# A six-layer local transformer: value and output weights multiplied per layer, probabilities normalised before the product with the values, four sequences under way

### What does this kernel compute?

```
def local_attention(q, k, v):              # windows of w = 32 tokens, nw = 4
    bk2, bv2 = (look(bk), look(bv))        # each window sees itself and the one before
    sim = jnp.einsum('bhwie,bhwje->bhwij', bq, bk2) * QK_SCALE
    sim = jnp.where(mask, -jnp.finfo(sim.dtype).max, sim)
    attn = jax.nn.softmax(sim, -1)
    out = jnp.einsum('bhwij,bhwje->bhwie', attn, bv2)
    return out.reshape(b, h, n, d)

def attn_layer(x, Wqkv, qs, ksc, Wo):
    q, k, v = jnp.split(x @ Wqkv, 3, -1)   # 128 -> 3 * 1024
    q, k, v = (sh(q), sh(k), sh(v))        # to heads
    q = l2norm(q) * qs
    k = l2norm(k) * ksc
    q = q * cos * scale + rotate_half(q) * sin * scale
    k = k * cos * inv + rotate_half(k) * sin * inv
    out = local_attention(q, k, v)
    return out.transpose(0, 2, 1, 3).reshape(b, n, INNER) @ Wo   # 1024 -> 128

def ffn_layer(x, g, bln, W1, b1, W2, b2):  # x with half of its features shifted by a token
    xn = (x - mu) / jnp.sqrt(var + 1e-05) * g + bln
    a, gate = jnp.split(xn @ W1 + b1, 2, -1)        # 2 * 341
    return a * jax.nn.gelu(gate, approximate=False) @ W2 + b2
```

### Which lines change?

- The products of value and output weights are formed on PE once per layer and head (`values_outputs`), 16 products of 64 rows for a layer, copied to SBUF by ACT. The values of a head then have 128 columns and are already in output space: four products with 512 columns for each half of the tokens where there were two.
- The product of probabilities and values adds up all heads in one PSUM bank, with 32 matmuls (128 rows, 32 columns of weights, 128 columns moving) for the 64 before. The transposes of the outputs and the projection are gone, and so are VectorE's division and ScalarE's two copies.
- So the probabilities are normalised ahead of their transposes: VectorE adds them up and inverts, and GpSimd multiplies (`probabilities`), two passes over 128x512 for a unit.
- `stages` has four units, a to d, on each engine, and new orders; banks are given out anew. The DMA that puts the middle windows' values in place moves twice as much.

The core of the diff:

```diff
         lcol = [sb(f"lcol{p}", [D, 8]) for p in range(2)]
-        wqkv = [t[:, 0:3 * INNER] for t in lw]
-        o_ = 3 * INNER
-        wout = [t[:, o_:o_ + INNER].rearrange("p (c n) -> p c n", n=D) for t in lw]
-        o_ += INNER
+        wqk = [t[:, 0:2 * INNER] for t in lw]
+        o_ = 2 * INNER
+        wvo = [t[:, o_:o_ + 2 * INNER].rearrange("p (k c n) -> p k c n", k=2, n=D) for t in lw]
+        o_ += 2 * INNER
         wff1 = [t[:, o_:o_ + 2 * HID] for t in lw]
         o_ += 2 * HID
...
         QKT = [part(s, 4 * K2, K2) for s in bufs]
-        LV = [part(s, 5 * K2, LH * (LD + 1)).rearrange("p (t c e) -> p t c e", t=2, e=LD + 1) for s in bufs]
...
         ps = [banks[:, 4 * s:4 * s + 4, :] for s in range(G)]
-        lb_tokens, lb_qk, lb_qkT, lb_v = 0, (0, 7, 4, 2), (7, 6, 5, 7), (3, 6)
-        lb_scores, lb_probs, lb_pv = ((2, 3), (2, 3)), (1, 4), ((0, 1), (4, 5))
-        lb_outputs = (1, 4)
-        lb_project, lb_xnT, lb_up, lb_down = 6, 5, (3, 0), 1
+        lb_tokens, lb_qk, lb_qkT, lb_v = 7, (6, 2, 2, 4), (4, 0, 3, 6), (6, 7, 1, 5)
+        lb_scores, lb_probs = ((4, 5), (0, 1)), (0, 6)
...
+        def layer_unit(p, lp, n):
+            if n >= 0:
+                return (n % G, At(p, lp, n // G))
+            if p:
+                return (n % G, At(0, lp, IT + n // G))
...
+            def rounds(p, lp, lo, hi, last=True):
+                for n in range(lo, hi):
+                    four = (layer_unit(p, lp, n - k) for k in range(4))
+                    if fresh and not last:
+                        stages(*four, fresh=(1 - p, lp + p, n - lo))
+                    else:
+                        stages(*four)
             def layer(p, lp, last):
-                q, lq = 1 - p, lp + p
-                with engine.Fori(0, IT - 1) as pr:
-                    stages((0, At(p, lp, pr + 1)), (1, At(p, lp, pr)), (0, At(p, lp, pr)))
-                    stages((1, At(p, lp, pr + 1)), (0, At(p, lp, pr + 1)), (1, At(p, lp, pr)))
+                rounds(p, lp, 0, 4)
+                with engine.Fori(2, IT - 1) as pr:
+                    stages((0, At(p, lp, pr)), (1, At(p, lp, pr - 1)), (0, At(p, lp, pr - 1)), (1, At(p, lp, pr - 2)))
+                    stages((1, At(p, lp, pr)), (0, At(p, lp, pr)), (1, At(p, lp, pr - 1)), (0, At(p, lp, pr - 1)))
                 if prepare and not last:
-                    prepare(q, lq)
-                stages(None if last else (0, At(q, lq, 0)), (1, At(p, lp, IT - 1)), (0, At(p, lp, IT - 1)))
-                stages(None if last else (1, At(q, lq, 0)), None if last else (0, At(q, lq, 0)), (1, At(p, lp, IT - 1)))
+                    prepare(1 - p, lp + p)
+                rounds(p, lp, B - G, B, last)
             if prepare:
                 prepare(0, 0)
-            stages((0, At(0, 0, 0)), None, None)
-            stages((1, At(0, 0, 0)), (0, At(0, 0, 0)), None)
+            layer(0, 0, False)
             with engine.Fori(0, DEPTH // 2 - 1) as lp:
-                for p in range(2):
-                    layer(p, lp, False)
-            for p in range(2):
-                layer(p, DEPTH // 2 - 1, p == 1)
+                layer(1, lp, False)
+                layer(0, lp + 1, False)
+            layer(1, DEPTH // 2 - 1, True)
+            for n in range(B, B + 3):
+                stages(*(layer_unit(1, DEPTH // 2 - 1, n - k) if n - k < B else None for k in range(4)))
         block = ctx.enter_context(nc.Block())
...
+            def middle_values0(s, w):
+                sp.wait_ge(l_vg, nth(0, w.it, s, 4, 1))
                 for odd in range(2):
                     at = 64 * odd
-                    sp.dma_start(LVM[s][at:at + 32, :, :], LV[s][at:at + 32, 1, :, :]).then_inc(l_vm, 16)
-                    sp.dma_start(LVM[s][at + 32:at + 64, :, :], LV[s][at + 32:at + 64, 0, :, :]).then_inc(l_vm, 16)
-
-            def shifted_tokens(s, unit):
-
-                sp.wait_ge(l_y1, unit + 1)
+                    for lo, near in ((at, 1), (at + 32, 0)):
+                        sp.dma_start(VGM[s][lo:lo + 32, 0:4, :], VG[s][lo:lo + 32, near, 0:4, :]).then_inc(l_vm[s], 16)
+            def middle_values1(s, w, edge=False):
+                if edge:
+                    sp.wait_ge(l_vg, nth(0, w.it, s, 4, 3))
+                for odd in range(2):
+                    at = 64 * odd
+                    for lo, near in ((at, 1), (at + 32, 0)):
+                        sp.dma_start(VGM[s][lo:lo + 32, 4:8, :], VG[s][lo:lo + 32, near, 4:8, :]).then_inc(l_vm[s], 16)
+            def shifted_tokens(s, w):
+                sp.wait_ge(l_y1, nth(0, w.it, s))
                 sp.dma_start(ysh[s][1:S, D:D + 64], y1[s][0:S - 1, 64:D]).then_inc(l_sh_ps, 16)
...
             def values(s, w, j):
-                heads = wqkv[w.p][:, K2:K2 + INNER].rearrange("p (c k e) -> p c k e", k=2, e=LD)
+                if j == 0:
+                    pe.wait_ge(l_rb, nth(0, w.it, s, 4, 1))
+                if j == 1:
+                    pe.wait_ge(l_wvo, 4 * (w.l + 1))
+                near, pairs = j % 2, slice(4 * (j // 2), 4 * (j // 2) + 4)
                 for odd in range(2):
-                    last = nc.tensor.matmul(banks[64 * odd:64 * odd + 64, lb_v[j], :].rearrange("p (c e) -> p c e", e=LD),
-                                            xsT[s][:, 64 * j:64 * j + 64], heads[:, :, odd, :], start=True, stop=True)
-                last.then_inc(l_v_ps, 1)
+                    last = nc.tensor.matmul(banks[64 * odd:64 * odd + 64, lb_v[j], :].rearrange("p (c n) -> p c n", n=D),
+                                            xsT[s][:, 64 * near:64 * near + 64], wvo[w.p][:, odd, pairs, :], start=True, stop=True)
+                last.then_inc(l_vg_ps, 1)
...
-            def probs_values(s, w, m, near=None):
+            def probs_values(s, w, m):
                 if m == 0:
-                    pe.compute_val(nth(0, w.it, s, 2, 0))
-                    pe.compute_val(64 * nth(0, w.it, s))
-                    if near:
-                        pe.compute_val(nth(0, near[1].it, near[0], 4, 1))
-                    pe.wait_ge(w1_loaded, 144)
-                    if near:
-                        pe.wait_ge(l_rb, nth(0, near[1].it, near[0], 4, 1))
                     pe.wait_ge(l_pT, nth(0, w.it, s, 2, 0))
-                    pe.wait_ge(l_vm, 64 * nth(0, w.it, s))
+                    pe.wait_ge(l_vm[s], 128 * (w.it + 1))
                 if m == 1:
-                    pe.compute_val(nth(0, w.it, s, 2, 1))
-                    if not isinstance(nth(0, w.it, s) - 1, int) or nth(0, w.it, s) - 1 > 0:
-                        pe.compute_val(nth(0, w.it, s) - 1)
-                    pe.wait_ge(w1_loaded, 144)
                     pe.wait_ge(l_pT, nth(0, w.it, s, 2, 1))
-                    follow(pe, l_xnT, nth(0, w.it, s) - 1)
-                for c in range(4):
+                for c in range(4 * m, 4 * m + 4):
                     for n in range(4):
-                        for odd in range(2):
-                            rows, out_rows = slice(64 * odd, 64 * odd + 64), slice(32 * n, 32 * n + 32)
-                            at = (4 * m + c) * S + 32 * n
-                            v = LVM[s][rows, 4 * m + c, :] if n == 2 else LV[s][rows, n // 2, 4 * m + c, :]
-                            last = nc.tensor.matmul(banks[out_rows, lb_pv[m][odd], c * 65:(c + 1) * 65],
-                                                    LPT[s][rows, at:at + 32], v, start=True, stop=True)
-                last.then_inc(l_pv_ps, 1)
-
-            def outputs_T(s, w, j):
-                if j == 0:
-                    pe.wait_ge(l_o, nth(0, w.it, s, 2, 0))
-                if j == 1:
-                    pe.wait_ge(l_o, nth(0, w.it, s, 2, 1))
-                for c in range(4):
-                    last = nc.tensor.transpose(banks[:, lb_outputs[j], c * S:(c + 1) * S],
-                                               LO[s][:, (4 * j + c) * 128:(4 * j + c + 1) * 128], ident[:, :])
-                last.then_inc(l_oT_ps, 1)
-
-            def project(s, w, j):
-                if j == 0:
-                    pe.wait_ge(l_oT, nth(0, w.it, s, 2, 0))
-                if j == 1:
-                    pe.wait_ge(l_oT, nth(0, w.it, s, 2, 1))
-                for c in range(4 * j, 4 * j + 4):
-                    last = nc.tensor.matmul(banks[:, lb_project, 0:D], LOT[s][:, c, :], wout[w.p][:, c, :],
-                                            start=(c == 0), stop=(c == 7))
-                if j:
+                        at = c * S + 32 * n
+                        v = VGM[s][:, c, :] if n == 2 else VG[s][:, n // 2, c, :]
+                        last = nc.tensor.matmul(banks[32 * n:32 * n + 32, lb_att, 0:D], LPT[s][:, at:at + 32], v,
+                                                start=(c == 0), stop=(c == 7))
+                if m:
                     last.then_inc(l_att_ps, 1)
...
+            def values_outputs(p, lp, half, first=None, second=None):
+                l = 2 * lp + p
```

(207 more changed lines are left out.)

315 lines of the change are left out of this document (164 added, 151 removed).

### What did one profiled run look like?

How to read it: one execution, slowest core, us unless ns; L and a number is a source line. 1 busy time by engine, 2 the same in 40 slices (tenths; PEclk the granted TensorE clock), 3 DMA queues, 4 the chain that set the end, 5 groups by cost and what they waited for, 6 DMA issues and landing times.

```text
span 2571.8 us, 102951 instructions
## 1 busy us (share of the span) xinstructions
PE 2435.8 (95%) x40706; PEld 1871.8 (73%) x40706; DVE 1918.9 (75%) x4712; ACT 1786.1 (69%) x3866; POOL 1499.8 (58%) x1919
## 2 busy tenths in 40 slices
PE   8899999999999999999999999999799988999898
PEld 6656776677666676677677767766698977999667
DVE  6778888888878888888888888887456877555564
ACT  6678887888778887788788878887454367333465
POOL 5666777777766777777777777766332056000572
PEclk9999999999999999999999999999899999999999
DMA  3200000110001100110011000000002000000022
GB/s 97 65 16 19 19 18 17 32 35 26 22 21 35 36 23 18 35 35 23 22 32 34 27 22 21 14 18 19 4 5 88 1 5 5 1 0 1 13 79 83
DMA packets 68574, 69.81 MB, mean 27 GB/s; under 512 B 37386, under 2 KB 43221, under 8 KB 67797
## 3 DMA queue, kind: packets, MB, share of 16 engines
q1 hardware_dynamic: 68436, 67.93, 9.4%
HBM read 38.16 MB, written 1.05 MB: 15 GB/s over the span
## 4 chain that ended last, share of the span: by engine, by line
PE 48%; POOL 26%; issue 17%; DVE 4%; ACT 3%; DMA 1%; POOLq 1%; DVEq 1%; SPq 0%; ACTq 0%
POOL area L1698 11%; POOL area L1712 9%; PE ps L814 5%; PE ps L1043 3%; PE ps L1027 3%; PE ps L1028 3%; PE ps L837 3%; PE ps L926 3%; PE ps L942 2%; PE ps L830 2%; PE ps L906 2%; PE ps L760 2%; PE ps L878 1%; POOL area L1720 1%; PE ps L864 1%
## 5 line engine op out<-in xcount | busy, mean ns | idle before, releaser
L1212 ACT ACTIVATE area<-ps 128x512 f32<-128x512 f32 (+4 forms) x1520 | 792.0, 536 | 239.5 <-PE ps L830 68.7
L1698 POOL TENSOR_TENSOR area<-area 128x512 f32<-128x512 f32 x384 | 486.3, 1277 | 121.0 <-DVE area L2187 120.8
L1712 POOL TENSOR_TENSOR area<-area,rnq 128x512 f32<-128x512 f32 x384 | 393.0, 1045 | 99.4 <-ACT rnq L1368 99.3
L814 PE MATMUL ps<-lw,area 128*128 128x512 f32 x768 | 397.9, 621 | 1.1 <-ACT area L1212 1.1
L1720 POOL TENSOR_TENSOR area<-area,mx 128x512 f32<-128x512 f32 x192 | 200.6, 1045 | 263.5 <-DVE mx L2215 263.5
L2185 DVE TENSOR_TENSOR area<-ps,table 128x512 f32<-128x512 f32 x384 | 261.2, 680 | 4.5 <-ACT area L1335 4.5
L2187 DVE TENSOR_TENSOR area<-ps,table 128x512 f32<-128x512 f32 x384 | 260.8, 679 | 0.0
L2166 DVE TENSOR_REDUCE ssq<-area 128x8 f32<-128x512 f32 x384 | 251.0, 674 | 0.0
L830 PE MATMUL ps<-ident,area 128*128 128x128 f32 x1536 | 216.9, 274 | 3.1 <-POOL area L1712 2.8
L1335 ACT ACTIVATE area<-ps 128x512 f32<-128x512 f32 x384 | 214.6, 587 | 6.6 <-PE ps L814 6.6
L1458 ACT ACTIVATE area<-ps 128x256 f32<-128x256 f32 x208 | 79.2, 384 | 201.1 <-PE ps L1028 201.1
(11 more groups left out here) (298 smaller groups left out, 5559.1 us busy)
## 6 DMA issues: line engine op xcount, KB each, us to landing
lvm<-area SPq DMA_DIRECT2D x384, 65.0 KB
lw<-in_wqkv SPq DMA_DIRECT2D x36, 256.0 KB
area<-in_moe_w SPq DMA_DIRECT2D x24, 256.0 KB, 2.8
lw<-in_wout SPq DMA_DIRECT2D x12, 256.0 KB
area<-area SPq DMA_DIRECT2D x96, 31.8 KB
ctxT<-in_ctxT SPq DMA_DIRECT2D x64, 38.5 KB, 1.8
lw<-in_moe_w SPq DMA_DIRECT2D x8, 256.0 KB, 2.8
lw<-in_wff SPq DMA_DIRECT2D x6, 341.0 KB
```

What stands on the lines that cost most here:

```text
L814: nc.tensor.matmul(banks[:, lb_qk[j], :], xsT[s], wqkv[w.p][:, j * 512:(j + 1) * 512], start=True, stop=True).then_inc(l_qk_ps, 1)
L1212: return nc.scalar.activation(dst, src, ACT.Identity if kw else ACT.Copy, **kw)
L1698: pool.tensor_tensor(QR[s][:, cols], QR[s][:, cols], RA[s][:, cols], ALU.add).then_inc(l_rsum, 1)
L1712: pool.tensor_tensor(rows, rows, rnq[s][:, 8 * j:8 * j + 8, None].to_broadcast([S, 8, LD]), ALU.mult).then_inc(l_qkn, 1)
```

### How long did it take before?

| What | Value |
| --- | --- |
| Device time, median | 2576.33 us |
| Span of the profiled execution | 2571.8 us |
| TensorE (PE) busy | 2435.8 us, 95% |
| PE weight loads (PEld) busy | 1871.8 us, 73% |
| VectorE (DVE) busy | 1918.9 us, 75% |
| ScalarE (ACT) busy | 1786.1 us, 69% |
| GpSimd (POOL) busy | 1499.8 us, 58% |
| DVE, product of outputs with 1/sum (L2232), 300 to 1800 us | 118.9 us, 691 ns each |
| Chain that ended last | PE 48%, POOL 26%, issue 17% |

### Faster or slower?

New time over old: 0.9848, so faster.

| | before | after |
| --- | --- | --- |
| Device time, median | 2575.44 us (2572.34 to 2577.92, 4 runs) | 2536.22 us (2532.11 to 2536.67, 4 runs) |
| Ratio to before | | 0.9848, 95% interval 0.9834 to 0.9862 |
| Span of the profiled execution | 2571.8 us | 2534.9 us |
| 95 rounds of the local transformer, in the trace | 1650.0 us, median 17.17 us | 1606.3 us, median 16.51 us |

39 us less, where 105 were forecast. A round is the time from one token transpose on TensorE to the next one, read off the starts in the timeline; there is one for each unit. Ordinary rounds come in two lengths by turns, 17.04 and 17.41 us before, 16.32 and 16.72 us after; the longer one ends where a small hardware loop of two rounds jumps back (with that loop written out all take 16.4 us).

A forecast was written before the change was run, and what follows sets the result against it. TensorE was taken to bound the local transformer; 96 units times 1.3 us gave 125 us less, plus 20 us for the weights, so about 2470 us, with a range of 2390 to 2580 us.

The forecast's parts named there:

- the sum of what leaves TensorE: TensorE's pieces in each unit of the local transformer, less the doubled values that come: net about 2.0 us less.
- the prediction's step: Product with the values on TensorE: 3.0 us a unit before, 2.3 us in the new form.
- stream as much as before: Product with the values: half as many matmuls, each with twice the columns, stream the same but load half as many weights.
- The transposes of the outputs: Piece that leaves TensorE in each unit: 1.2 us less.
- the projection: Piece that leaves TensorE in each unit: 2.0 us less.
- The doubled values: Piece added to TensorE in each unit, as the values double: 1.9 us more.
- The waits: Three engines at over 90% of the round; waits eat about a third of the gain, giving 16.0 to 16.2 us a unit.
- GpSimd's two new passes: Between exponentials and transposes: two passes of the 1045 ns kind, 2.1 us on top of 12.3, so 14.4 us a unit.
- The layer boundaries: Products of weights at each layer: six times 16 small matmuls and a wait for their copies, some 20 us in all.
- The way to the other side: GpSimd's added passes hold up each round on the scores-to-output chain: 17.8 us a unit, 2630 us; slower by over 0.2%: 0.13.

### Why the gain was a third of the forecast

The kernel became faster, 2536 us for 2575, and the forecast was 2470 us with a range that began at 2390 and ended at 2580 us. The direction held, the size did not. The main cause is that the new form of the product with the values costs TensorE 0.58 us more in each round, where the forecast had it cost 0.7 us less.

**The step that failed** is the sum of what leaves TensorE, and in it the product of the probabilities with the values. The prediction added the busy times of that line's two rows, 131.8 + 126.5 us over 86 units, to 3.0 us, and put the new form at 2.3 us. From start to start the old product took 1.44 us in a round and the new one takes 2.02 us. A saving of 0.7 us was in truth a cost of 0.58 us, an error of 1.3 us in each of 96 rounds, about 120 us. The run that shows it changed only the form of this product in the old kernel, and the kernel went from 2574 to 2652 us, where the prediction's step asks for about 2510.

There were two mistakes in one. The two rows belong to matmuls that alternate between two source buffers; each row's busy time contains the other's, so that their sum counts the stretch twice. With the new form put into the old kernel the same two rows gave 3.94 us for a product that lasted 1.91 us. The other mistake was "stream as much as before": 64 matmuls of 64 rows by 32 columns moving 65 columns, and 32 of 128 rows by 32 columns moving 128, move about the same number of columns (4160 and 4096), but of the first kind twice as many run side by side. The Trainium skill says so in "TensorEngine Tiling (Array Packing)", Tiling Modes: an array split into 64x32 has 8 tiles, one split into 128x32 has 4. The trace agrees in direction: 1.44 and 2.02 us. It is less than twice as long because the old form did not run at the rate of its columns, which would have given 0.87 us; the last section has the sums.

**Smaller terms of the same sum.** The transposes of the outputs cost 0.87 us and not 1.2, the projection 1.85 and not 2.0: a row's busy time runs to the modelled ends of its last matmuls, which lie inside the next group. The doubled values were right (1.9 forecast, 1.87 measured). All in all TensorE's pieces fell by 0.27 us in a round and not by 2.0. The Trainium skill warns of this measure in "Perfetto Trace Analysis", Identifying the Most-Contended Engine: the busy share of matmuls tells little of headroom, because they are pipelined. Here it was 1458 and 1463 us of 1500 in two kernels whose rounds differ by 0.66 us.

**The waits.** The forecast had 0.6 to 0.8 us of each round for waits on three engines at over 90%, with GpSimd's two new passes first. That was wrong too, and it hid a part of the first error. The passes cost what was said (1042 ns each), but they cost nothing in sum: with the new multiplication cut from 512 columns to 8 the kernel took 2536.9 us, the same. Waits shrank instead of growing. TensorE's visible idle time in the two kinds of ordinary rounds was 0.18 and 0.54 us before and is 0 and 0.21 us now, on average 0.25 us less; it stood ahead of the scores and for VectorE's token copy. The old round lost another 0.18 us to GpSimd's subtraction (made small, it brought the old kernel to 2552 us). With the 0.27 us of the pieces that makes 0.70 us, and the two kinds of rounds fell by 0.72 and 0.69 us. The sum is worked out from separate runs and traces, and that it fits so closely is partly luck, because modelled ends can hide waits; no run has the new orders without the new algebra.

**The layer boundaries.** 20 us were set aside for the products of the weights and their wait. The products cost 1.09 us in each of ten rounds and some 2.6 us ahead of the first. But the new order also made a long round in each of four later layers, some 3.3 us more than its neighbours, which the prediction did not see: SyncE waits for the end of the last layer and issues a weight load ahead of the small copies, and VectorE, with the shifted tokens now early in its order, stands 4.5 us. With the loads one round later and nothing else moved the kernel took 2522.6 us. In the traces the rounds went from 1650.0 to 1606.3 us: 95 times 0.66 us less by the median round, and 19 us more on balance in the rounds that are not ordinary. The start and the rest of the program took some 7 us more; the rest varied as much between kernels that share it.

**What the forecast could not have had even with the right sum.** The new round has a second limit beside TensorE's own work. With two of the four products for the values cut from 512 to 16 columns, 1.3 us less of TensorE's time in a round, the kernel still took 2521.5 us, and TensorE idled 1.1 us ahead of the product with the values, for ScalarE's copy of the probabilities. With half of that product left out, 0.85 us, the kernel fell to 2489.7 us. This points to a circle of waits of some 16.4 us, from one round's piece over the other engines to the next round's, that goes through the product with the values and not through the values; it is inferred from these two runs and not traced. Where else it goes is open: moving VectorE's statistics of the shifted tokens behind other work made the kernel 20 us slower. One more run put the old algebra's amount of work, 8 transposes and 8 products on stand-in data, just ahead of the product with the values in the run with the shortened values. It took 2762 us, 2.5 us more in each round for 2.8 us of pieces: what is laid on this circle costs nearly its full length.

**The way to the other side** (GpSimd's passes on the chain, 2630 us) did not come about, as the unchanged time with the small multiplication shows. That the time still lay in the range of 2390 to 2580 us owes something to luck: the sum of the pieces was 1.7 us in a round too good, and the waits 1.1 us too bad.

### What carries over to other kernels?

Price a TensorE piece by the start of the next piece in the timeline, never by adding the busy times of rows that interleave. Before counting moved columns as equal, count how many of the small matmuls run side by side. And when a round is rebuilt, look once at each kind of round, the first of a layer and the jump of each loop too: here 35 us lay in those, nearly as much as the whole change had brought, by later loads, loops written out and tables formed in halves.

### What did the runs show of the hardware?

- Matmuls of 128 rows by 32 columns ran four side by side at the rate of their columns, and each stretch of them cost some 0.15 us on top, not each matmul. A projection of 512 columns takes 0.86 us from start to start, 1.68 ns a column. 32 matmuls of 130 columns should then take 32 x 130 / 4 x 1.68 = 1.75 us, and took 1.91 in one stretch. 32 of 128 columns should take 1.72 and took 2.02 in two stretches of 16; 32 of 64 columns should take 0.86 and took 1.17 in two stretches. The extra is 0.16, 0.30 and 0.31 us. The rate shows inside the stretch too: in the timeline with 130 columns the rows begin 0.11 us apart for four records, that is two matmuls.
- Matmuls of 64 rows by 32 columns did not reach that rate. 64 of them with 65 columns, eight side by side, should take 0.87 us, and took 1.44; their 128 records begin on average 10 ns apart, where the rate asks for 7. What held them no run shows.
- A place where the hardware loop over two layers jumped back cost some 12 us by the sum of the rounds (15.9 us by the medians), 10 us of it in the two rounds beside it. TensorE stood 4.93 us there, and when it took up work again its granted clock was at the lower level, 1.2 GHz, for 6.8 us. A jump of the small loop inside a layer cost TensorE 0.3 us; written out, it gained 4.7 us by the medians and 6.6 us by the rounds.
- Taking 1.3 us of TensorE's time out of a round gained 0.15 us, and taking 0.85 us out of another place gained 0.5 us, in a kernel whose TensorE is 97.5% busy from 300 to 1800 us. A full engine is not yet the limit.
